# Ten products of zeros on the tensor engine, ahead of four waits in the tail of a GRU and expert block

## The chip, the cores and the metric

The kernel runs on all 8 NeuronCores of one Trainium2 chip. Each core computes its own half of one batch entry, and no core waits for another. The metric is the device time in microseconds of the slowest core, so one late core sets it. The two runs of the kernel before took 86.22 and 87.58 us, median 86.9 us.

## What is computed

The reference takes x of 4 x 1024 tokens with 128 features and applies two gated residual blocks. Biases and the small modulation product are left out of this cut:

```python
h = _layernorm(x) * (1 + ca) + sa
x_in, x_skip = silu(h @ W1 + b1), silu(h @ W2 + b2)          # 128 -> 512
z, h_tilde = sigmoid(x_in @ Wz + bz), x_in @ Wh + bh         # 512 -> 512
h_t = (1 - z_t) * h_{t-1} + z_t * h_tilde_t                  # scan over the tokens
x = x + ga * ((x_skip + h) @ Wo + bo)                        # 512 -> 128
h = _layernorm(x) * (1 + cb) + sb
x_attn = _layernorm(h, ln_g, ln_b) @ attn_w + attn_b + h
y = gelu(x_attn @ w1[e] + b1[e]) @ w2[e] + b2[e]             # expert e by block of 256 tokens
x = x + gb * gelu(y @ next_w + next_b)
```

## The kernel before

Every product is made of fp16 parts: a weight and a moving operand are each split into a high and a low part, and three products (high x high, low x high, high x low) are added up in PSUM. A core holds 8 tiles of 128 tokens; the last four are its own, the first four only feed the scan. The first four tiles are one group of 512 columns. The core's own four tiles go through in three parts, `PARTS`: part 0 has tiles 0 and 1, part 1 has tile 2, part 2 (`LAST`) has tile 3.

The order on every engine is written out by hand, and an engine goes through its list in that order, so an instruction that waits holds up all behind it. The tensor engine (PE) runs the wide products of the GRU (lines 919, 920 and 923, the helper `product`) up to about 65 us. Then comes what is called the tail here. Its head on PE, in order:

- `output_block(1, j)`: the output product of part 1, four planes j, six products of 128 columns in every two planes (lines 1036 and 1040).
- `turn_h2(0)`, `next_bias_product()`, `residual_start()`: two transposes of the normalised tiles of part 0, one narrow product, and one product that starts the accumulation of part 2.
- `output_block(2, 0)` and `output_block(2, 1)`: each has two high products (line 1036), a wait for the low half `s_lo` from GpSimd, and a low product (line 1040).
- `attention(0)`: waits for `h2T_lo` from VectorE (DVE); six products (line 1064).
- `output_block(2, 2)` and `output_block(2, 3)`.
- `attention_turn(0)`: two transposes of `xa` (line 1074), which wait for DVE.
- `turn_h2(1)`: one transpose (line 1054).
- `expand_high(0, 0)`: the first products of the expert for part 0 (lines 1086 and 1087), which wait for `xa_hi` from ScalarE (ACT).

From there PE has the experts of all three parts, the last products (lines 1128 and 1133), and then ACT, DVE and one DMA finish the output. The result of one step of this chain feeds the next one on another engine.

`bank[0]` is a bank of PSUM. It holds the output product of part 0 until DVE's `residual1(0)` (line 647), which counts up `s_x1`, has read it. After that nothing writes it until `expand_high(0, 0)`, whose products start it anew. `keep_busy(psum, count)` exists before the change: `count` products of a 128x128 block of zeros with 512 columns of zeros (line 928). It is used three times in the first 9 us, 15 products in all.

Of the kernel before, what the change touches and what calls it, by code (L numbers as in the profile page):

```python
# [46 lines left out]
LAST = len(PARTS) - 1  # L47
# [30 lines left out]
def build_program():  # L78
# [12 lines left out]
    with ExitStack() as ctx:  # L91
# [3 lines left out]
        def sem(name):  # L95
            return ctx.enter_context(nc.semaphore(name))

        bank = [ctx.enter_context(nc.psum_tensor(f"bank{i}", [P, N], F32)) for i in range(8)]
# [100 lines left out]
        s_o_psum, s_x1, s_last_x1, s_u2 = sem("s_o_psum"), sem("s_x1"), sem("s_last_x1"), sem("s_u2")  # L199
# [13 lines left out]
        def part_cols(p):  # L213

            return slice(PARTS[p].start * P, PARTS[p].stop * P)
# [7 lines left out]
        def expert(p):  # L223

            return PARTS[p].start // SLOT_TILES
# [6 lines left out]
        def tile_cols(i):  # L232
            return slice(i * P, (i + 1) * P)

        def plane(j):
            return slice(j * P, (j + 1) * P)
# [679 lines left out]
        def _(pe):  # L916
# [8 lines left out]
            def keep_busy(psum, count):  # L925

                for _ in range(count):
                    nc.tensor.matmul(psum[:], zeros[:, 0:P], zeros[:], start=True, stop=True)  # L928
# [97 lines left out]
            def output_block(p, j):  # L1026
                if j == 0:
                    if p == 0:
                        pe.wait_ge(s_w_lo["wo"], 1)
                        pe.wait_ge(s_b, J)  # L1030
                pe.wait_ge(s_s_hi[j], p + 1)
                psum = [out_bank[p][:, tile_cols(i - PARTS[p].start)] for i in PARTS[p]]
                at = [tile_cols(i) for i in PARTS[p]]
                for k, w in enumerate((w_hi, w_lo)):
                    for i in range(len(PARTS[p])):
                        nc.tensor.matmul(psum[i], s_hi[:, j, at[i]], w["wo"][:, j], start=(j, k, i) == (0, 0, 0) and p < LAST,
                                         stop=False)
                pe.wait_ge(s_s_lo[p][j], 1)
                for i in range(len(PARTS[p])):
                    mm = nc.tensor.matmul(psum[i], s_lo[:, j, at[i]], w_hi["wo"][:, j], start=False,  # L1040
                                          stop=j == J - 1 and i == len(PARTS[p]) - 1)
                if j == J - 1:
                    mm.then_inc(s_o_psum, 1)

            def residual_start():

                pe.wait_ge(s_xg, PT)
                pe.wait_ge(s_b, J * (LAST + 1) + 3)
                nc.tensor.matmul(out_bank[LAST][:, 0:D], ident64[:], xg[:, PT - 1], start=True, stop=False)

            def turn_h2(p):
                for i in PARTS[p]:
                    pe.wait_ge(s_h2, i + 1)
                    mm = nc.tensor.transpose(turn_bank[p][:, tile_cols(i - PARTS[p].start)], h2[:, i], ident[:])
                mm.then_inc(s_h2T_psum, 1)

            def attention(p):

                pe.wait_ge(s_h2T_lo, p + 1)
                psum = [turn_bank[p][:, tile_cols(i - PARTS[p].start)] for i in PARTS[p]]  # L1060
                passes = ((h2T_hi, w_hi), (h2T_hi, w_lo), (h2T_lo, w_hi))
                for k, (v, w) in enumerate(passes):
                    for i in range(len(PARTS[p])):
                        mm = nc.tensor.matmul(psum[i], v[:, tile_cols(PARTS[p].start + i)], w["wa"][:, 0],
                                              start=k == 0 and i == 0, stop=k == 2 and i == len(PARTS[p]) - 1)
                mm.then_inc(s_attn_psum, 1)

            def attention_turn(p):

                if p == LAST:  # L1070
                    pe.wait_ge(s_last_x1, 1)
                for i in PARTS[p]:
                    pe.wait_ge(s_xa, i + 1)
                    mm = nc.tensor.transpose(attend_bank[p][:, tile_cols(i - PARTS[p].start)], xa[:, i], ident[:])
                mm.then_inc(s_xa_psum, 1)

            def expand_high(p, pair):

                n = f"up{expert(p)}"
                if pair == 0:  # L1080
                    pe.wait_ge(s_xa_hi, p + 1)
                    if p == 0:
                        pe.wait_ge(s_x1, 2)
                for j in (2 * pair, 2 * pair + 1):
                    first = p != 1 or j == 2 * pair
                    nc.tensor.matmul(up_bank[p][j], w_hi[n][:, 0, plane(j)], xa_hi[:, part_cols(p)], start=first, stop=False)  # L1086
                    nc.tensor.matmul(up_bank[p][j], w_lo[n][:, 0, plane(j)], xa_hi[:, part_cols(p)], start=False, stop=False)  # L1087

            def expand_low(p, pair):
                if pair == 0:  # L1090
                    pe.wait_ge(s_xa_lo, p + 1)
                for j in (2 * pair, 2 * pair + 1):
                    final = p != 1 or j == 2 * pair + 1
                    nc.tensor.matmul(up_bank[p][j], w_hi[f"up{expert(p)}"][:, 0, plane(j)], xa_lo[:, part_cols(p)],  # L1094
                                     start=False, stop=final).then_inc(s_up_psum, 1)
# [40 lines left out]
            def next_bias_product():  # L1136

                pe.wait_ge(s_w_lo["wo"], 1)
                pe.wait_ge(s_b, J)
                nc.tensor.matmul(bank[3][:, 0:POSTS], raw["wn"][:, 0], cols[:, C_EB2:C_EB2 + POSTS], start=True, stop=True  # L1140
                                 ).then_inc(s_next_bias_psum, 1)
# [48 lines left out]
            for j in range(J):  # L1190
                output_block(0, j)
# [6 lines left out]
            for j in range(J):  # L1198
                output_block(1, j)
            turn_h2(0)  # L1200
            next_bias_product()
            residual_start()
            for j in range(2):
                output_block(2, j)
            attention(0)
            for j in range(2, 4):
                output_block(2, j)
            attention_turn(0)
            turn_h2(1)
            expand_high(0, 0)  # L1210
            expand_low(0, 0)
            attention(1)
# [104 lines left out]
```

## Time and profile before

| | us |
|---|---|
| two runs | 86.22 and 87.58, median 86.9 |
| the profiled execution, its own time | 87.29 |
| its span on the slowest core (core 6) | 85.8 |
| spans of the eight cores | 83.0 to 85.8 |
| PE busy, core 6 | 75.1 (88% of the span) |
| DVE busy | 67.6 (79%) |
| ACT busy | 45.8 (53%) |
| GpSimd busy | 32.3 (38%) |
| by die, median span | 83.6 and 84.1 |

The busy time of a product in these rows runs to its modelled end, so queued products overlap: how long a product holds the engine is read from the distance of starts. The tail can be read on any core, and the eight cores run the same list of instructions.

### The profile page before, as it was taken

To read this page: it belongs to the slowest core of one execution; us is meant where nothing else is said; L and a number is where in the kernel's file an instruction comes from. 1 tells how busy PE (TensorE), PEld (TensorE's weight loads), DVE (VectorE), ACT (ScalarE), POOL (GpSimd) and SP (SyncE) were. 2 spreads that over 40 slices of the span, in tenths; PEclk is the share of its full clock that TensorE was granted. 3 is DMA by queue.
4 is the path that set the end of the run, shared out by engine and by line. 5 is a ranking of instruction groups with operands and counts; after the bars stand their busy time and mean duration, and the time that the engine had idled before them with its cause. 6 is when DMAs were issued, how large, how long until landed. Compare 5 with 4: busy or idle time off the path is not lost.

```text
span 85.8 us, 2151 instructions; the slowest of 8 cores (83.0 to 85.8 us)
## 1 busy us (share of the span) xinstructions
PE 75.1 (88%) x612; PEld 50.3 (59%) x612; DVE 67.6 (79%) x188; ACT 45.8 (53%) x107; POOL 32.3 (38%) x53
## 2 busy tenths in 40 slices
PE   1997649489999999999999999999999668999950
PEld 0354116234444454444488888999999544789730
DVE  2184862999999998999998049969999999649950
ACT  0604525659999901993007611592479313559840
POOL 4045178928049950000000002354166557453500
PEclk9999999999999999999999999999999985559995
DMA  0879999997100000000000000000000000000012
GB/s 0 217 200 209 225 331 388 225 302 248 61 4 0 0 0 0 0 0 0 0 8 0 0 0 4 0 11 0 0 8 0 0 0 4 0 8 0 4 61 61
DMA packets 3467, 5.52 MB, mean 64 GB/s; under 512 B 512, under 2 KB 1792, under 8 KB 3456
## 3 DMA queue, kind: packets, MB, share of 16 engines
q1 hardware_dynamic: 3024, 5.06, 20.6%
q10 hardware_dynamic: 432, 0.33, 1.3%
q8 instruction: 5, 0.08, 0.3%
q14 instruction: 6, 0.05, 0.2%
HBM read 5.13 MB, written 0.26 MB: 63 GB/s over the span
## 4 chain that ended last, share of the span: by engine, by line
PE 61%; DVE 14%; issue 10%; DMA 7%; SPq 1%; POOL 1%; ACT 1%; DVEq 0%; ACTq 0%
PE bank L923 14%; PE bank L920 14%; PE bank L919 14%; DMA x_all<-x 7%; PE bank L1104 3%; PE bank L956 2%; DVE hs L631 2%; PE bank L1086 2%; DVE bb L613 2%; PE bank L1087 2%; DVE stats L559 2%; PE bank L1094 2%; DVE xm_lo L597 2%; POOL rstd L312 1%; PE bank L1109 1%
## 5 line engine op out<-in xcount | busy, mean ns | idle before, releaser
L324 POOL TENSOR_TENSOR s_lo<-wh_raw,s_hi 128x128 f16<-128x128 f32 (+1 forms) x10 | 6.1, 608 | 27.6 <-ACT s_hi L447 27.6
L923 PE MATMUL bank<-xin_lo,wh_hi 128*128 128x128 f16 (+2 forms) x64 | 15.9, 272 | 0.0
L919 PE MATMUL bank<-xin_hi,wh_hi 128*128 128x128 f16 (+2 forms) x64 | 15.9, 272 | 0.0
L920 PE MATMUL bank<-xin_hi,wh_lo 128*128 128x128 f16 (+2 forms) x64 | 15.9, 272 | 0.0
L923 PE MATMUL bank<-xin_lo,wz_hi 128*128 128x128 f16 (+2 forms) x64 | 15.9, 272 | 0.0
L919 PE MATMUL bank<-xin_hi,wz_hi 128*128 128x128 f16 (+2 forms) x64 | 15.9, 272 | 0.0
L920 PE MATMUL bank<-xin_hi,wz_lo 128*128 128x128 f16 (+2 forms) x64 | 15.9, 272 | 0.0
L434 ACT ACTIVATE z<-bank,cols_sb 128x128 f32<-128x128 f32 (+2 forms) x16 | 7.6, 474 | 8.3 <-PE bank L923 8.3
L312 POOL TENSOR_TENSOR rstd<-var_eps,minus_half 128x2 f32<-128x2 f32 (+1 forms) x10 | 7.2, 721 | 9.9 <-DVE var_eps L570 9.9
L613 DVE SCALAR_TENSOR_TENSOR bb<-bank,bh,z 128x128 f32<-128x128 f32 (+2 forms) x16 | 7.4, 463 | 3.4 <-PE bank L923 3.4
L447 ACT ACTIVATE s_hi<-wh_raw 128x128 f16<-128x128 f32 (+1 forms) x12 | 4.0, 345 | 7.9 <-DVE wh_raw L639 7.9
L318 POOL TENSOR_TENSOR xin_lo<-hs,xin_hi 128x512 f16<-128x512 f32 x4 | 6.4, 1633 | 3.5 <-ACT xin_hi L418 3.5
L436 ACT ACTIVATE a<-bank,minus_bz 128x128 f32<-128x128 f32 (+2 forms) x16 | 7.6, 475 | 0.0
L919 PEld LDWEIGHTS bank<-xin_hi,wz_hi 128*128 128x128 f16 x64 | 6.3, 98 | 2.2
L923 PEld LDWEIGHTS bank<-xin_lo,wh_hi 128*128 128x128 f16 x64 | 6.3, 98 | 2.1
L923 PEld LDWEIGHTS bank<-xin_lo,wz_hi 128*128 128x128 f16 x64 | 6.3, 98 | 2.1
L919 PEld LDWEIGHTS bank<-xin_hi,wh_hi 128*128 128x128 f16 x64 | 6.3, 98 | 2.1
L920 PEld LDWEIGHTS bank<-xin_hi,wh_lo 128*128 128x128 f16 x64 | 6.3, 98 | 2.1
L920 PEld LDWEIGHTS bank<-xin_hi,wz_lo 128*128 128x128 f16 x64 | 6.3, 98 | 2.1
L928 PE MATMUL bank<-zeros 128*128 128x512 f16 x15 | 5.4, 511 | 1.9 <-DVE zeros L771 1.9
L551 DVE SCALAR_TENSOR_TENSOR wh_lo<-wh_raw,wh_hi 128x512 f16<-128x512 f32 x4 | 6.3, 1644 | 0.0
L463 ACT ACTIVATE xin<-bank,cols_sb 128x128 f32<-128x128 f32 (+1 forms) x12 | 4.3, 405 | 2.9 <-PE bank L1094 2.9
(155 smaller groups left out, 176.4 us busy)
## 6 DMA issues: line engine op xcount, KB each, us to landing
wz_raw<-wz SPq DMA_DIRECT2D x2, 512.0 KB, 9.1
wh_raw<-wh SPq DMA_DIRECT2D x2, 512.0 KB, 11.8
w_raw<-w SPq DMA_DIRECT2D x2, 256.0 KB, 6.1
up_raw<-up SPq DMA_DIRECT2D x2, 256.0 KB, 10.7
dn_raw<-dn SPq DMA_DIRECT2D x2, 256.0 KB, 11.0
x_all<-x SPq DMA_DIRECT2D x1, 256.0 KB, 6.3
wmod_sb<-wmod SPq DMA_DIRECT2D x1, 256.0 KB, 6.5
wo_raw<-wo SPq DMA_DIRECT2D x1, 256.0 KB, 10.9
```

What stands on the lines that cost most here:

```text
L312: nc.gpsimd.tensor_tensor(rstd[n][:, at], var_eps[n][:, at], minus_half[:, 0:len(tiles)], ALU.pow).then_inc(s_rstd[n], 1)
L318: nc.gpsimd.tensor_tensor(xin_lo[:, j, N:], xin_plane(1, j), xin_hi[:, j, N:], ALU.subtract).then_inc(s_xin_lo1, 1)
L324: nc.gpsimd.tensor_tensor(s_lo[:, j, at], s32[:, j, at], s_hi[:, j, at], ALU.subtract).then_inc(s_s_lo[p][j], 1)
L434: nc.scalar.activation(z[:, j, at], gate_bank(grp, j), ACT.Sigmoid, scale=UNSCALE, bias=cols[:, C_BZ + j:C_BZ + j + 1]).then_inc(s_z, 1)
L436: nc.scalar.activation(a[:, j, at], gate_bank(grp, j), ACT.Sigmoid, scale=-UNSCALE, bias=minus_bz[:, j:j + 1]).then_inc(s_a, 1)
L463: nc.scalar.activation(dst[:, j, at], up_bank[p][j], ACT.Gelu, scale=UNSCALE, bias=cols[:, C_EB1 + J * expert(p) + j:C_EB1 + J * expert(p) ...
L551: nc.vector.scalar_tensor_tensor(out=w_lo[n][:, at], in0=(source or raw[n])[:, at], scalar=WSCALE, in1=w_hi[n][:, at], op0=ALU.mult, op1=A ...
L613: nc.vector.scalar_tensor_tensor(out=bb[:, j, at], in0=hidden_bank(grp, j), scalar=bh64[:, j:j + 1], in1=z[:, j, at], op0=ALU.add, op1=ALU ...
L919: nc.tensor.matmul(psum, w_hi[n][:, block, w_cols], v_hi, start=first, stop=False)
L920: nc.tensor.matmul(psum, w_lo[n][:, block, w_cols], v_hi, start=False, stop=False)
L923: return nc.tensor.matmul(psum, w_hi[n][:, block, w_cols], v_lo, start=False, stop=final)
L928: nc.tensor.matmul(psum[:], zeros[:, 0:P], zeros[:], start=True, stop=True)
```

## The change

```diff
                         nc.tensor.matmul(psum[i], s_hi[:, j, at[i]], w["wo"][:, j], start=(j, k, i) == (0, 0, 0) and p < LAST,
                                          stop=False)
+                if (p, j) == (LAST, 1):
+                    keep_busy(bank[0], 3)
                 pe.wait_ge(s_s_lo[p][j], 1)
...
             residual_start()
+            pe.wait_ge(s_x1, 1)
             for j in range(2):
                 output_block(2, j)
+            keep_busy(bank[0], 3)
             attention(0)
             for j in range(2, 4):
                 output_block(2, j)
+            keep_busy(bank[0], 2)
             attention_turn(0)
             turn_h2(1)
+            keep_busy(bank[0], 2)
             expand_high(0, 0)
```

Ten products of zeros are added on PE, in four groups of 3, 3, 2 and 2, each in front of a product that waits for another engine. They write `bank[0]`, and a wait for `s_x1` guards it. Nothing reads what they write. No other engine's list changes, and nothing is removed or moved.

On PE, at the second plane of `output_block(2, ...)` and at `attention(0)`, the list before stands so (from the second plane's high products, `s_hi`, on):

```order
461 L1036 MATMUL bank<-wo_hi,s_hi 128x128 [waits s_s_hi_1]
462 L1036 MATMUL bank<-wo_lo,s_hi 128x128
463 L1040 MATMUL bank<-wo_hi,s_lo 128x128 [waits s_s_lo_2_1]
464 L1064 MATMUL bank<-wa_hi,h2T_hi 128x128 [waits s_h2T_lo]
465 L1064 MATMUL bank<-wa_hi,h2T_hi 128x128
```

and the list of the change, in which lines 1040 and 1064 have become 1042 and 1066:

```order
461 L1036 MATMUL bank<-wo_hi,s_hi 128x128 [waits s_s_hi_1]
462 L1036 MATMUL bank<-wo_lo,s_hi 128x128
463 L928 MATMUL bank<-zeros 128x512 x3
464 L1042 MATMUL bank<-wo_hi,s_lo 128x128 [waits s_s_lo_2_1]
465 L928 MATMUL bank<-zeros 128x512 x3
466 L1066 MATMUL bank<-wa_hi,h2T_hi 128x128 [waits s_h2T_lo]
```

Three products of zeros stand ahead of the low product that waits for GpSimd's `s_lo`, and three ahead of the first product that waits for DVE's `h2T_lo`. On PE again, at `attention_turn(0)`, `turn_h2(1)` and `expand_high(0, 0)`, before:

```order
473 L1040 MATMUL bank<-wo_hi,s_lo 128x128 [waits s_s_lo_2_3]
474 L1074 MATMUL bank<-ident,xa 128x128 [waits s_xa] x2
475 L1054 MATMUL bank<-ident,h 128x128 [waits s_h2]
476 L1086 MATMUL bank<-xa_hi,up_hi 128x256 [waits s_xa_hi,s_x1]
477 L1087 MATMUL bank<-xa_hi,up_lo 128x256
```

and in the change, where 1074, 1054 and 1086 have become 1076, 1056 and 1088:

```order
475 L1042 MATMUL bank<-wo_hi,s_lo 128x128 [waits s_s_lo_2_3]
476 L928 MATMUL bank<-zeros 128x512 x2
477 L1076 MATMUL bank<-ident,xa 128x128 [waits s_xa] x2
478 L1056 MATMUL bank<-ident,h 128x128 [waits s_h2]
479 L928 MATMUL bank<-zeros 128x512 x2
480 L1088 MATMUL bank<-xa_hi,up_hi 128x256 [waits s_xa_hi,s_x1]
```

Two stand ahead of the transposes of `xa`, and two between the transpose of `h2` and the expert's first product.

## Rows read from the trace of the kernel before

**Rows 1.** The page: busy tenths of PE and its clock in 40 slices.

```profile
PE   1997649489999999999999999999999668999950
PEclk9999999999999999999999999999999985559995
```

**Rows 2.** All cores: span and mean granted TensorE clock.

```profile
core 1: 84.5 us, clock 0.978
core 2: 83.9 us, clock 0.996
...
core 6: 85.8 us, clock 0.949
```

**Rows 3.** Stretches of core 6: length, busy (x instructions) by engine, PEclk, DMA, GB/s.

```profile
68.00:70.00 2.00, 1.04 (x13) 0.78 (x13) 2.00 (x11) 0.51 (x2) 1.09 (x3) 1.00 0.00 0
70.00:72.00 2.00, 1.43 (x6) 0.79 (x6) 1.99 (x12) 0.83 (x3) 1.14 (x3) 0.54 0.01 4
74.00:76.00 2.00, 2.00 (x12) 1.47 (x11) 1.37 (x7) 1.21 (x5) 1.18 (x2) 0.50 0.00 0
76.00:78.00 2.00, 2.00 (x23) 1.88 (x21) 1.36 (x4) 0.92 (x4) 0.67 (x1) 0.76 0.03 8
```

**Rows 4.** Stretches, the same columns: core 2, whose clock stayed full.

```profile
68.00:70.00 2.00, 0.80 (x12) 0.71 (x13) 2.00 (x11) 0.51 (x2) 1.09 (x3) 1.00 0.00 0
70.00:72.00 2.00, 1.29 (x10) 0.69 (x8) 1.99 (x11) 0.74 (x3) 1.14 (x3) 1.00 0.01 4
```

**Rows 5.** Timeline of PE, core 6: start, us, engine, line, operation, [idle before <-releaser].

```profile
65.77 0.22 PE L1036 MATMUL bank<-wo_hi,s_hi 128*128 128x128 f16 x1
...
67.51 0.22 PE L1036 MATMUL bank<-wo_lo,s_hi 128*128 128x128 f16 x1
68.29 0.22 PE L1040 MATMUL bank<-wo_hi,s_lo 128*128 128x128 f16 x1 [0.57 <-POOL s_lo L324]
69.18 0.27 PE L1064 MATMUL bank<-wa_hi,h2T_hi 128*128 128x128 f16 x2 [0.67 <-DVE h2T_lo L700]
...
69.79 0.22 PE L1040 MATMUL bank<-wo_hi,s_lo 128*128 128x128 f16 x1
70.29 0.70 PE L1074 MATMUL bank<-ident,xa 128*128 128x128 f32 x2 [0.28 <-DVE xa L693]
71.00 0.45 PE L1054 MATMUL bank<-ident,h 128*128 128x128 f32 x1
71.73 0.37 PE L1086 MATMUL bank<-xa_hi,up_hi 128*128 128x256 f16 x1 [0.28 <-ACT xa_hi L455]
...
82.60 0.22 PE L1133 MATMUL bank<-y_lo,wn_hi 128*128 128x128 f16 x1
```

**Rows 6.** Timeline of PE on core 2, the same columns: head, fourth wait and end.

```profile
66.00 0.22 PE L1036 MATMUL bank<-wo_hi,s_hi 128*128 128x128 f16 x1
...
71.24 0.30 PE L1054 MATMUL bank<-ident,h 128*128 128x128 f32 x1 [0.16 <-DVE h L676]
71.82 0.27 PE L1086 MATMUL bank<-xa_hi,up_hi 128*128 128x256 f16 x1 [0.28 <-ACT xa_hi L455]
...
80.82 0.22 PE L1133 MATMUL bank<-y_lo,wn_hi 128*128 128x128 f16 x1
```

**Rows 7.** Timeline of core 1: head and end of its tail.

```profile
65.76 0.22 PE L1036 MATMUL bank<-wo_hi,s_hi 128*128 128x128 f16 x1
...
81.42 0.22 PE L1133 MATMUL bank<-y_lo,wn_hi 128*128 128x128 f16 x1
```

**Rows 8.** Products of zeros at the start of core 6, as its timeline has them.

```profile
1.87 3.56 PE L928 MATMUL bank<-zeros 128*128 128x512 f16 x8 [1.87 <-DVE zeros L771]
...
8.00 1.03 PE L928 MATMUL bank<-zeros 128*128 128x512 f16 x4
```

**Rows 9.** The same products on core 2 by their line: duration ns min/median/max.

```profile
L928 PE MATMUL bank<-zeros x15: 376/380/631, 1.9 to 8.5; 128*128 128x512 f16 x15
```

**Rows 10.** Timeline of DVE on core 6: the read of the bank that is written.

```profile
59.68 0.42 DVE L647 SCALAR_TENSOR_TENSOR x<-bank,xg 128x256 f32<-128x256 f32 x1
```

## The prediction

> **What bounds the kernel now.** I read the page first. From the 10th to the 31st slice PE is busy for nine tenths or more, then come two slices at 6 tenths, the second of them with the clock already at 8 tenths, and behind it three slices at 5 tenths of the clock [rows 1]. The thin part is the head of the tail, where PE waits for other engines; the low clock is what follows it.
>
> Next the view of all cores, because the slowest one is the time. Core 6 has 85.8 us at a mean clock of 0.949; core 2 has 83.9 us at 0.996 [rows 2]. So the slowest core is not the one with the most work (all have the same list) but the one whose clock was low for longest.
>
> Third, the stretches. On core 6 the clock is full from 68 to 70, 0.54 from 70 to 72, 0.50 up to 76 and 0.76 from 76 to 78 [rows 3]: it fell to the 1.2 GHz level shortly after 70 and returned shortly before 77. Before the fall PE had worked 1.04 us of 2.00. Core 2 worked even less in the same stretch, 0.80 and then 1.29 us, and stayed at the full level throughout [rows 4]. So a thin stretch of this size is a risk that some cores lose and others don't; the rows don't show what draws the lot. Cores 1 and 6 lost it, core 2 kept it [rows 2].
>
> Fourth, what the fall costs, from the timelines. I measure the tail from the first product of `output_block(1, 0)` to the last product of all. Core 2 with a full clock: 66.00 to 80.82, 14.82 us [rows 6]. Core 6: 65.77 to 82.60, 16.83 us [rows 5], so 2.01 us more. Core 1, which was at the low level for about half as long (mean clock 0.978 [rows 2]): 65.76 to 81.42, 15.66 us [rows 7], 0.84 us more. While the clock is low PE is busy without a gap (2.00 of 2.00 us from 74 to 76 [rows 3]), so what it loses by the clock goes straight into the end.
>
> Within the head of the tail, PE is held by four waits, before the low product (0.57 us idle by GpSimd's `s_lo`), before `attention(0)` (0.67 by DVE's `h2T_lo`), before the transposes of `xa` (0.28 by DVE) and before `expand_high(0, 0)` (0.28 by ACT) [rows 5]. There the other engines set the pace, not PE.
>
> **The change, part by part.** It removes and moves nothing. It adds one guard wait and ten products.
>
> The guard: `s_x1` reaches 1 when DVE's line 647 is done, which starts at 59.68 and takes 0.42 [rows 10]. PE comes to the wait after 65.77 [rows 5], over 5 us later. Cost 0; cover would have to shrink by 5 us.
>
> The price of a product of zeros at the full level: four of them take 1.03 us from first start to last end, and one alone takes 0.38 at its median, so the distance of starts is (1.03 - 0.38) / 3 = 0.22 us [rows 8, 9]. At the low level eight take 3.56 and one alone at most 0.63: (3.56 - 0.63) / 7 = 0.42 us [rows 8, 9].
>
> Does it fit in front of each wait? A product of 128 columns holds the engine 0.06 us; PE is free from the last start plus that.
> - First wait: free from 67.51 + 0.06 = 67.57 to 68.29, 0.72 us. Three products need 0.65. Spare 0.07.
> - Second: 68.29 + 0.06 = 68.35 to 69.18, 0.83 us. Need 0.65. Spare 0.18.
> - Third: 69.79 + 0.06 = 69.85 to 70.29, 0.44 us. Two products need 0.43. Spare 0.01 [rows 5].
> - Fourth, on core 2 since core 6 is at the low level by then: the transpose starts at 71.24. I take 0.11 us for it, an estimate: twice the 0.06 of an fp16 product, since it is of 32 bits. So 71.35 to 71.82, 0.47 us [rows 6]. Need 0.43. Spare 0.04.
>
> At the full level all ten are hidden under the waits, by margins of 0.01 to 0.18 us. The results that other engines wait for (transposes, the last low product) stand ahead of their group, so none of them comes later by it. What is not certain is whether the waiting product starts in the same instant as before when the engine has only just been freed. The bound from below is 0. From above, I allow each of the last two waits, which lie on the path that ends last, a weight load of 0.1 us, an estimate of twice an fp16 product's hold, since the load of the waiting operand may not lie beside the last product of zeros: 0.2 us. I take 0.1 in all. The first two waits are not at the end of the chain by themselves; DVE's `xa` follows `attention(0)`, whose wait has 0.18 to spare.
>
> What the ten do for the clock: they put 10 x 0.22 = 2.2 us of work into a stretch of four microseconds in which PE waited. From 67.57 to 71.82 only a residue of the idle time is left (0.07 + 0.18 + 0.01 + 0.04, with the seams). That products of zeros count as work for the clock the start of the kernel shows: core 6 streams nothing else of size from 1.87 to 5.43, 0.42 us apart, and at 8.00 their distance is 0.22 [rows 8]. With the stretch filled, PE is as busy there as in the forty microseconds before it, in which no slice shows a low clock [rows 1]. I expect every core to keep the full level to the end of its last product.
>
> A rule of the Trainium skill stands against the change. "TensorE: Matmul & The Clock Gate", section "Why this matters for your kernels", ties the lower clock to idle gaps that are several times longer than any wait here; by it waits of 0.3 to 0.7 us would not cost the clock, and filling them would give nothing but the risk below. The rows say otherwise so far: the clock fell behind exactly this stretch, with no longer gap before it [rows 3, 5].
>
> **The sum.** The profiled execution took 87.29 us with a span of 85.8 on core 6, so 1.5 us lie around the span. Core 6 without its fall: 85.8 - 2.0 = 83.8. Core 1: 84.5 - 0.8 = 83.7. Core 2 has nothing to gain: 83.9 [rows 2]. The slowest is then core 2 with 83.9, and 83.9 + 1.5 + 0.1 for late starts = 85.5 us. That is 1.8 us under the profiled execution's 87.29 (2.1%), but 1.4 us under the median of 86.9 (1.6%). The two other times fit the same picture: 86.22 less one short fall (0.84) is 85.4, and 87.58 less a long one (2.01) is 85.6. The time of before is therefore a mixture of executions in which the worst late core fell once or for twice as long, and what goes away is this mixture.
>
> **The rivals.**
> - *Clock kept everywhere* (the forecast): 85.5, its own range 85.0 to 86.0. For it: without their falls cores 1, 2 and 6 lie within 0.2 us of each other. Chance 0.76.
> - *A fall is left on a late core*: the fill comes too late or too thin for a core whose lot is bad, for instance because the thin stretch before `output_block(2, 0)` (the transposes, a product of two columns) is not filled, or because zeros count less than data. One short fall costs 0.84: 83.8 + 0.84 + 1.5 + 0.1 = 86.2. For it: in core 6 the clock stayed low through 70 to 76 although PE was busy all the time from 72 on [rows 3], so busyness by these rows is not all that counts. Chance 0.14.
> - *The clock falls all the same, and the zeros then cost* (the side of slower, and what the page's rule would make of it): once the level is 1.2 GHz, two zeros need 0.84 in front of a wait. In front of the fourth wait core 6 has 71.00 + 0.22 (the transpose at the low level, twice the estimate above) = 71.22 to 71.73, 0.51 us [rows 5], so 0.33 us are added to the path; if the fall comes before 69.85, the third wait too, 0.84 - 0.44 = 0.40. 87.29 + 0.33 = 87.6, with both 88.0. It decides from the point where the clock is low ahead of 71 on the core that is last. Against it: it needs the zeros not to hold the clock, while at the start they raise it. Chance 0.10.
>
> **How the numbers follow.** Likeliest 85.5. From below: nothing starts late (0.1 less), and the latest core reaches its tail 0.4 us earlier than core 2 did here; the heads of the tail at 65.76, 65.77 and 66.00 [rows 5 to 7] make the first 0.2 of that plausible, and twice as much is my allowance. So the low end is 85.0. From above: to leave out no more than 2 in 10 the range takes in the remaining single fall, 86.2, with 0.2 for late starts: 86.4. A measurement of this kernel can tell about 2% from no change. Faster by over 2% means under 85.2 against 86.9; that is the low end of the forecast's own range, or a before that draws more long falls: 0.24. Slower by over 2% is over 88.6, beyond even the third case's 88.0: 0.03. Within 2%: 0.73.
>
> **What would show it.** In the profile after: PEclk 1.00 on all eight cores in every stretch from 60 us to the last product; a tail of 14.8 to 15.0 us on every core; spans up to 84.0, the slowest one a core with a late front rather than a low clock; ten products of line 928 between 67.5 and 71.8 at 0.22 us each; the waiting products at the same distances from the tail's head as before (2.5, 3.4, 4.5 and 5.8 us), or up to 0.1 later. A stretch with 0.50 behind the zeros, or zeros 0.42 apart, would prove the second or third case. The waiting products 0.2 us or more late at a full clock would mean the fit of the third and fourth group was misjudged.

## The result, and the profile after

The changed kernel takes 85.67 us at the median of 19 runs, the kernel before 86.92 us of 18 runs on the same chip. The ratio is 0.9905, 95% interval 0.9878 to 0.9931: faster by about 1%, clear of noise, and inside the 2% that the forecast called no change. (The ratio leaves out the slowest executions of both kernels: of the change one of 95.76 us, in which the four cores of one die had mean clocks of 0.84 to 0.91, and of the kernel before executions whose slowest core, wherever its clock is listed, had a mean clock of 0.93 to 0.95, so it lies nearer to 1 than the ratio of the medians, 85.67 / 86.92 = 0.986.) The forecast was 85.5 us.

The page after, the same rows as [rows 1] with the span's line. Its slowest core is core 3.

```profile
span 84.0 us, 2172 instructions; the slowest of 8 cores (82.6 to 84.0 us)
PE   1989547488999999999999999999999999999950
PEclk9999999999999999999999999999999999999999
```

Both features of [rows 1] are gone: the two slices at 6 tenths in PE's row and the 8, 5, 5, 5 in the clock's row. The view of all cores, which answers to [rows 2]:

```profile
core 3: 84.0 us, clock 0.998
...
core 7: 83.8 us, clock 0.978
```

Core 7 has the mean clock of a core that lost the level once. But it did not lose it in the tail. Its stretches (length, then busy time and instructions of PE, PEld, DVE, ACT, GpSimd, then PEclk) show where:

```profile
6.00:8.00 2.00, 1.04 (x5) 0.29 (x3) 1.61 (x9) 0.63 (x1) 1.74 (x4) 1.00 0.96 179
8.00:10.00 2.00, 1.94 (x6) 0.90 (x7) 1.62 (x12) 1.06 (x2) 0.14 (x1) 0.60 1.01 286
...
70.00:72.00 2.00, 1.84 (x13) 0.91 (x10) 1.99 (x11) 0.87 (x3) 1.13 (x3) 1.00 0.02 4
```

It fell in the start of the kernel, behind a stretch of 1.04 us of work in 2.00, and it is full at 70 to 72. It reached its tail at 65.87, before core 3, which had no such fall and came at 66.12. One core doesn't price an early fall: over all executions of the change under 90 us the 14 cores with a mean clock below 0.985 have a mean span of 83.9 us, the other 138 one of 83.5.

The stretches of core 3, the same columns, which answer to [rows 3] and [rows 4]:

```profile
68.00:70.00 2.00, 1.98 (x18) 0.89 (x16) 2.00 (x10) 0.51 (x2) 1.09 (x3) 1.00 0.00 0
70.00:72.00 2.00, 1.84 (x15) 0.93 (x13) 1.99 (x12) 0.63 (x2) 1.14 (x3) 1.00 0.01 4
...
76.00:78.00 2.00, 2.00 (x29) 1.67 (x27) 2.00 (x9) 1.90 (x8) 1.21 (x4) 1.00 0.03 8
```

PE works 1.98 and 1.84 us of 2.00 where core 6 had 1.04 and 1.43, and DVE's columns are as they were. The timeline of PE on core 3, which answers to [rows 5] and [rows 6] (start, us, engine, line, operation; the new lines are 1042, 1066, 1076, 1056 and 1088):

```profile
66.12 0.22 PE L1036 MATMUL bank<-wo_hi,s_hi 128*128 128x128 f16 x1
...
67.87 0.22 PE L1036 MATMUL bank<-wo_lo,s_hi 128*128 128x128 f16 x1
67.92 0.81 PE L928 MATMUL bank<-zeros 128*128 128x512 f16 x3
68.65 0.22 PE L1042 MATMUL bank<-wo_hi,s_lo 128*128 128x128 f16 x1
68.70 0.81 PE L928 MATMUL bank<-zeros 128*128 128x512 f16 x3
69.54 0.27 PE L1066 MATMUL bank<-wa_hi,h2T_hi 128*128 128x128 f16 x2
...
70.20 0.59 PE L928 MATMUL bank<-zeros 128*128 128x512 f16 x2
70.65 0.56 PE L1076 MATMUL bank<-ident,xa 128*128 128x128 f32 x2
71.36 0.30 PE L1056 MATMUL bank<-ident,h 128*128 128x128 f32 x1 [0.16 <-DVE h L676]
71.50 0.59 PE L928 MATMUL bank<-zeros 128*128 128x512 f16 x2
71.94 0.27 PE L1088 MATMUL bank<-xa_hi,up_hi 128*128 128x256 f16 x1
...
80.89 0.22 PE L1135 MATMUL bank<-y_lo,wn_hi 128*128 128x128 f16 x1
```

Measured from the tail's head at 66.12, the four waiting products start at 2.53, 3.42, 4.53 and 5.82 us. On core 2 before they stood at 2.53, 3.42, 4.53 and 5.82 as well. Seven of the eight cores agree with this within 0.02 us. Three zeros took 0.81 us with the last one's end, so (0.81 - 0.38) / 2 = 0.22 us each. The tail is 80.89 - 66.12 = 14.77 us. The tails of the other cores, read in the same way, are 14.72 to 14.79 us and one of 14.96 (core 1); before they were 14.76 to 14.82 on three cores, 15.66 to 15.85 on four and 16.83 on core 6.

Core 1 is the exception. Its last three waiting products come 0.21 us late, at 3.63, 4.74 and 6.03 us from its head at 65.59 (the first, at 2.43, is 0.10 early). The pair of scans on DVE ahead of them is longer there than on core 3 (1.07 against 0.85 us), and `attention(0)` still has to wait for DVE behind the zeros (core 1's lines first, then core 3's):

```profile
66.89 1.07 DVE L631 TENSOR_TENSOR_SCAN hs<-a,hs,bb 128x128 f32<-128x128 f32 x2
...
69.22 0.27 PE L1066 MATMUL bank<-wa_hi,h2T_hi 128*128 128x128 f16 x2 [0.33 <-DVE h2T_lo L700]
```

```profile
67.43 0.85 DVE L631 TENSOR_TENSOR_SCAN hs<-a,hs,bb 128x128 f32<-128x128 f32 x2
```

So on this core DVE was late, and not PE behind its zeros. Why the scans took longer on this one core is open.

### The profile page after: what moved, and what is told of

Same layout as the page of the kernel before. It is cut to its first block, busy times and chain, and to the rows that moved or that the text cites. A ratio compares the mean times of both kernels' runs of the same rounds, so it can differ in the third digit from the quotient of the medians.

```text
span 84.0 us, 2172 instructions; the slowest of 8 cores (82.6 to 84.0 us)
## 1 busy us (share of the span) xinstructions
PE 74.5 (89%) x622; PEld 48.7 (58%) x622; DVE 68.3 (81%) x188; ACT 45.8 (54%) x107; POOL 32.2 (38%) x53
## 4 chain that ended last, share of the span: by engine, by line
PE 60%; DVE 14%; issue 10%; DMA 8%; SPq 1%; ACT 1%; POOL 1%; DVEq 0%; ACTq 0%
PE bank L923 15%; PE bank L920 15%; PE bank L919 15%; DMA x_all<-x 8%; PE bank L956 2%; PE bank L1106 2%; DVE stats L559 2%; DVE hs L631 2%; DVE bb L613 2%; DVE xm_lo L597 2%; PE bank L1111 1%; POOL rstd L312 1%; DVE wh_raw L639 1%; PE bank L1096 1%; PE bank L1088 1%
## 5 line engine op out<-in xcount | busy, mean ns | idle before, releaser
L928 PE MATMUL bank<-zeros 128*128 128x512 f16 x25 | 8.1, 454 | 1.9 <-DVE zeros L771 1.9
L631 DVE TENSOR_TENSOR_SCAN hs<-a,bb 128x512 f32<-128x512 f32 x4 | 4.9, 1225 | 0.7 <-DVE bb L613 0.5
```

Of the source, the lines that this page charges most:

```text
L631: nc.vector.tensor_tensor_scan(hs[:, j, GROUPS[grp]], a[:, j, at], bb[:, j, at], state, ALU.mult, ALU.add).then_inc(s_scan, 1)
```

## The experiments

All kernels are variants of the changed one, and "before" was measured beside each set. "Lost in the tail" counts the cores of the profiled execution whose clock fell between the tail's head and its last product. The last column counts, over all its executions under 90 us, the cores with a mean clock below 0.985; an early fall as core 7 had it counts there too, so it is not 0 even for a good kernel. For the kernel before it has the three sets in which it was measured again. In all 38 of those executions the slowest core is one with a mean clock below 0.985; for the change it is in 3 of 19.

| kernel | zeros per wait | us, median | before | ratio (95%) | lost in the tail | clock below 0.985 |
|---|---|---|---|---|---|---|
| before | none | | | | 5 of 8 | 73 of 104, 97 of 144, 39 of 56 |
| change | 3, 3, 2, 2 | 85.67 | 86.92 | 0.9905 (0.9878 to 0.9931) | 0 | 14 of 152 |
| e_guard | none | 87.36 | 87.34 | 0.9998 (0.995 to 1.0047) | 3 | 50 of 80 |
| e_front6 | 3, 3, 0, 0 | 86.08 | 87.34 | 0.989 (0.9824 to 0.9957) | 0 | 6 of 32 |
| e_back4 | 0, 0, 2, 2 | 86.0 | 87.34 | 0.9883 (0.9814 to 0.9951) | 0 | 3 of 32 |
| e_short | ten of 128 columns | 86.18 | 87.34 | 0.9897 (0.9817 to 0.9977) | 1 | 6 of 32 |
| e_again | 3, 3, 2, 2 | 85.94 | 87.06 | 0.9891 (0.9831 to 0.9951) | 0 | 3 of 32 |
| e_over | 4, 4, 3, 3 | 86.0 | 87.06 | 0.9904 (0.9869 to 0.9938) | 0 | 5 of 72 |
| e_data | 3, 3, 2, 2, of data | 85.89 | 87.06 | 0.9896 (0.9836 to 0.9955) | 0 | 6 of 32 |
| e_g4 | 0, 0, 0, 2 | 86.88 | 87.06 | 0.999 (0.9941 to 1.004) | 6 | 51 of 88 |
| e_g3 | 0, 0, 2, 0 | 85.85 | 87.0 | 0.9862 (0.9804 to 0.992) | 0 | 3 of 32 |
| e_one | 1, 1, 1, 1 | 85.82 | 87.0 | 0.9856 (0.9788 to 0.9923) | 0 | 2 of 32 |

**The guard alone.**

```diff
             pe.wait_ge(s_x1, 1)
...
-            keep_busy(bank[0], 3)
-            keep_busy(bank[0], 2)
-            keep_busy(bank[0], 2)
```

and the three in `output_block` are gone too.

> Only the wait for s_x1 ahead of output_block(2, 0) is kept, none of the ten products of zeros. My theory (the zeros hold the clock, the wait costs nothing): the time of before, 86.9 us within 0.4, with tails of 15.7 us or more on the cores that lose the clock and 14.8 on those that keep it, and the low product of the second plane at 2.5 us from the tail's head as before. Rival (the gain came from the guard or from where the code lies): 85.7 us and a full clock on all eight cores.

Ratio 0.9998, with an interval of half a per cent to either side: no effect of the guard or of the place of the code is seen, and the gain is the zeros'. Its slowest core, core 0, shows the cost of one fall. From its stretches (columns as above) and its timeline:

```profile
70.00:72.00 2.00, 1.29 (x11) 0.70 (x8) 1.99 (x12) 0.65 (x3) 1.14 (x3) 1.00 0.01 4
72.00:74.00 2.00, 2.00 (x13) 1.36 (x13) 1.69 (x8) 1.29 (x5) 1.31 (x3) 0.57 0.00 0
```

```profile
66.09 0.22 PE L1036 MATMUL bank<-wo_hi,s_hi 128*128 128x128 f16 x1
...
82.30 0.22 PE L1133 MATMUL bank<-y_lo,wn_hi 128*128 128x128 f16 x1
```

Here the clock fell only after 72, and the tail is 16.21 us, 1.4 more than 14.8. Cores 1 and 4 fell shortly after 70 and have 15.84 and 15.68. So one fall costs 0.9 to 1.4 us, and more the later it comes: where the clock fell 4.8 to 5.0 us behind the head the tails are 15.66 to 15.68 us (cores 0, 1 and 4 of before, core 4 here), at 5.3 to 5.5 us they are 15.84 and 15.85 (core 1 here, core 7 of before), and at 6.2 us 16.21.

**Only the first two groups.**

```diff
-            keep_busy(bank[0], 2)
             attention_turn(0)
             turn_h2(1)
-            keep_busy(bank[0], 2)
             expand_high(0, 0)
```

> Only the first two groups (3 and 3 zeros) are kept. My theory (what counts is work in the thin stretch from 67.5 to 72 us as a whole): six zeros are 1.3 of the 2.2 us, so most cores keep the full level; 85.6 to 86.1 us, at most one core in eight with a tail over 15.2. Rival (the last two waits are where the clock is lost, since it fell between 69.4 and 70.6 on the cores of before): the falls stay as before, 86.9 us.

All eight tails are 14.73 to 14.79 us; the rival, that the clock is lost by the last two waits, is out.

**Only the last two groups.**

```diff
-                if (p, j) == (LAST, 1):
-                    keep_busy(bank[0], 3)
...
                 output_block(2, j)
-            keep_busy(bank[0], 3)
             attention(0)
```

> Only the last two groups (2 and 2 zeros) are kept. My theory: 0.9 of the 2.2 us of work are back, and they stand behind most of the falls of before (69.4 to 70.6 us in the cores' records; the third group starts at about 69.9). So the falls largely stay, and the zeros then hold PE 0.42 us each at the low level and delay the last two waits by 0.3 to 0.7: 86.5 to 87.5 us. Rival (these four alone hold the clock): 85.7 us, every tail 14.8.

My theory missed here. The four zeros hold the clock on all eight cores (tails 14.72 to 14.78 us), at 0.9883. Core 6 shows how thin the stretch in front of them may be. (The stretches are cut at fixed times, so how much of the thin part falls into 68 to 70 depends on when a core's tail begins; core 6 began at 66.54.)

```profile
68.00:70.00 2.00, 0.76 (x8) 0.41 (x7) 2.00 (x9) 0.86 (x4) 0.87 (x2) 1.00 0.00 0
70.00:72.00 2.00, 1.84 (x18) 1.24 (x19) 1.99 (x11) 0.28 (x1) 1.14 (x3) 1.00 0.00 0
```

**Ten short ones.**

```diff
+            def touch(psum, count):
+                for _ in range(count):
+                    nc.tensor.matmul(psum[:, 0:P], zeros[:, 0:P], zeros[:, 0:P], start=True, stop=True)
...
-                    keep_busy(bank[0], 3)
+                    touch(bank[0], 3)
```

and so at all four places.

> All ten products of zeros stand where they do in the change, but with 128 columns in place of 512, so each holds PE for 0.06 us and not 0.22: 0.56 us of work in all. My theory (the time that PE streams counts): most of the falls stay, 86.4 to 86.9 us, tails of 15.7 us on some cores. Rival (any product in each wait, a shorter unbroken idle stretch, is enough): 85.7 us and a full clock on all cores.

Again less is needed than I thought: seven of eight cores kept the clock. Core 3 lost it, with a tail of 15.86 us:

```profile
70.00:72.00 2.00, 1.84 (x9) 1.10 (x10) 1.99 (x12) 0.84 (x3) 1.12 (x3) 0.70 0.02 4
72.00:74.00 2.00, 2.00 (x13) 1.47 (x12) 1.37 (x7) 1.02 (x3) 0.85 (x2) 0.50 0.00 0
```

So 0.56 us of work in the waits already protects most cores, but not all; with 2.2 us none of the sixteen cores of the two profiled executions (change and e_again) was lost.

**The change again**, no edit.

> The changed kernel once more, as the yardstick for the others of this set and for the kernels with fewer zeros. My theory: 85.6 to 86.0 us, ratio to the kernel before 0.985 to 0.991, tails of 14.8 us and the full clock on all eight cores through the tail. Rival (the six- and four-zero kernels at 86.0 to 86.1 us are slower than the change, so all ten are needed): the change stays at 85.7 while before stays at 87.3, ratio 0.981.

0.9891, against 0.9905 in the first measurement. Against before the kernels with fewer zeros or shorter ones give 0.986 to 0.990, with intervals that overlap: what the change has beyond e_front6 or e_back4 can't be told from nothing.

**One zero more in each group.**

```diff
-                    keep_busy(bank[0], 3)
+                    keep_busy(bank[0], 4)
...
-            keep_busy(bank[0], 2)
+            keep_busy(bank[0], 3)
```

and so at the other two.

> One product of zeros more in each of the four groups (4, 4, 3, 3). My theory (a zero holds PE 0.216 us, and the spares in front of the waits are 0.07, 0.18, 0.01 and 0.04 us): the waiting products come late by 0.14, 0.18, 0.40 and 0.58 us, at 2.67, 3.60, 4.93 and 6.40 us from the tail's head; tails of 15.3 to 15.4 us at the full clock, time 0.6 us over the change, about 86.3. Rival (the groups have room that the starts don't show, since a waiting product needs its weights first): less than 0.2 us late, the change's time.

The timeline of PE on core 7, the slowest:

```profile
66.42 0.22 PE L1036 MATMUL bank<-wo_hi,s_hi 128*128 128x128 f16 x1
...
69.08 0.22 PE L1042 MATMUL bank<-wo_hi,s_lo 128*128 128x128 f16 x1
69.14 1.03 PE L928 MATMUL bank<-zeros 128*128 128x512 f16 x4
70.00 0.28 PE L1066 MATMUL bank<-wa_hi,h2T_hi 128*128 128x128 f16 x2
...
70.67 0.81 PE L928 MATMUL bank<-zeros 128*128 128x512 f16 x3
71.32 0.38 PE L1076 MATMUL bank<-ident,xa 128*128 128x128 f32 x2
71.83 0.30 PE L1056 MATMUL bank<-ident,h 128*128 128x128 f32 x1
71.97 0.81 PE L928 MATMUL bank<-zeros 128*128 128x512 f16 x3
72.62 0.27 PE L1088 MATMUL bank<-xa_hi,up_hi 128*128 128x256 f16 x1
...
81.36 0.22 PE L1135 MATMUL bank<-y_lo,wn_hi 128*128 128x128 f16 x1
```

The waiting products stand at 2.66, 3.58, 4.90 and 6.20 us from the head: late by 0.13, 0.16, 0.37 and 0.38. The first three are near what the fit said (0.14, 0.18 and 0.40), the fourth is not (0.58). And the tail is 14.94 us, 0.17 longer than on core 3 of the change, where 0.5 to 0.6 was expected; the time is 86.0 us against 85.94 for the change in the same set. DVE's rows show where the 0.17 comes from. Here are its `xa` ahead of the third wait and its last operation, first on this core, then on core 3 of the change:

```profile
70.62 0.61 DVE L693 SCALAR_TENSOR_TENSOR xa<-bank,rstd,h_biased 128x128 f32<-128x128 f32 x2
...
82.15 0.35 DVE L737 SCALAR_TENSOR_TENSOR result<-g,gates,bank 128x128 f32<-128x128 f32 x1 [0.29 <-ACT g L476]
```

```profile
70.15 0.61 DVE L693 SCALAR_TENSOR_TENSOR xa<-bank,rstd,h_biased 128x128 f32<-128x128 f32 x2
...
81.68 0.35 DVE L737 SCALAR_TENSOR_TENSOR result<-g,gates,bank 128x128 f32<-128x128 f32 x1 [0.26 <-ACT g L476]
```

From the head of the tail `xa` starts at 4.20 us against 4.03, and the last operation at 15.73 against 15.56: 0.17 late both times. So the delay that reaches the end is already in DVE before the third and the fourth wait. It is the one at `attention(0)`, the second wait, whose product feeds `xa`. The transpose of `h2` waits for DVE too and comes 0.17 late (5.41 against 5.24), whatever the third group did; the fourth wait is late by that and by its own extra zero. The 0.2 us that the last two waits are late beyond DVE's 0.17 do not reach the end. This is read from the rows; no run delays the second wait alone.

**Data in place of zeros.**

```diff
+                    nc.tensor.matmul(psum[:], w_hi["wh"][:, 0, 0:P], xin_hi[:, 0, 0:N], start=True, stop=True)
```

in all ten.

> The ten products take real data (a block of the high weights of wh and 512 columns of the high xin) in place of zeros; their result is unused as before. My theory (the length of the work counts, not the values): the same as the change within 0.2 us, tails of 14.8 us, clock full. Rival (the values count for the clock, by power): another clock on some cores or another time by more than 0.5 us.

85.89 against 85.94 us for the change in the same set, tails 14.71 to 14.79 us: the values don't matter.

**Only the fourth group.**

```diff
-            keep_busy(bank[0], 2)
             attention_turn(0)
             turn_h2(1)
             keep_busy(bank[0], 2)
```

and without the first two groups.

> Only the last group is kept, two zeros between turn_h2(1) and the expert's first product. It measures the third case of the prediction, zeros that run at the low level. My theory: cores whose clock falls before about 71 us still lose it, and there the two zeros hold PE 0.42 us each, so the expert's first product comes 6.1 to 6.3 us after the tail's head in place of 5.9, and the tail is up to 17.1 us; about 87.0 to 87.6 us. Rival (these two alone hold the clock as the four did): every tail 14.8 and 85.8 to 86.2 us.

The clock is lost on six of eight cores. Core 4, the slowest but for a tie, by its stretches and its timeline:

```profile
70.00:72.00 2.00, 1.56 (x12) 0.87 (x10) 1.99 (x12) 0.43 (x2) 1.14 (x3) 0.79 0.01 4
72.00:74.00 2.00, 2.00 (x11) 1.28 (x10) 1.24 (x6) 0.53 (x3) 1.38 (x3) 0.50 0.00 0
```

```profile
66.16 0.22 PE L1036 MATMUL bank<-wo_hi,s_hi 128*128 128x128 f16 x1
...
71.41 0.45 PE L1054 MATMUL bank<-ident,h 128*128 128x128 f32 x1 [0.16 <-DVE h L676]
71.65 1.06 PE L928 MATMUL bank<-zeros 128*128 128x512 f16 x2
72.50 0.42 PE L1086 MATMUL bank<-xa_hi,up_hi 128*128 128x256 f16 x1
...
82.15 0.22 PE L1133 MATMUL bank<-y_lo,wn_hi 128*128 128x128 f16 x1
```

Two zeros hold PE from 71.65 to 72.50, 0.42 us each at the low level, and the expert's first product starts at 6.34 us from the head, where the fallen cores 1, 4 and 6 of before have 5.94 to 5.96 and the fallen cores 0 and 7 of before 5.82. The tail is 15.99 us, against 15.66 to 15.68 on the cores without these zeros that fell at about the same place (core 1 of before, core 4 of e_guard). This is the third case of the prediction, made to happen: its price is 0.4 to 0.5 us at the wait and about 0.3 at the end. In the time this is not seen: the ratio is 0.999, and the interval reaches to 1.004. Four of the six cores fell before their zeros began, cores 6 and 7 while the two zeros ran.

**Only the third group**, as e_g4 but with the two zeros ahead of `attention_turn(0)` instead.

```diff
+            keep_busy(bank[0], 2)
             attention_turn(0)
             turn_h2(1)
-            keep_busy(bank[0], 2)
```

> Only the third group is kept, two zeros (0.43 us) ahead of the transposes of xa. With only the fourth group, as much work, six of eight cores lost the clock. Theory A (place decides: work must lie ahead of where the clock falls, 69.4 to 71.8 us, and the third group starts at about 70): fewer falls than with the fourth group, at most three cores of eight, 86.2 to 86.7 us. Theory B (only the amount decides): as many falls as with the fourth group, 86.9 us.

The same work, one wait earlier, and no core is lost: tails 14.76 to 14.79 us, 0.9862. Theory B is out by 0 against 6 cores of eight, and by 3 of 32 against 51 of 88 in the mean clocks. The stretches of core 2, whose span is the longest and whose tail begins at 66.48:

```profile
68.00:70.00 2.00, 0.76 (x9) 0.46 (x7) 2.00 (x10) 0.79 (x4) 0.94 (x2) 1.00 0.00 0
70.00:72.00 2.00, 1.84 (x17) 1.07 (x15) 1.99 (x12) 0.35 (x1) 1.14 (x3) 1.00 0.00 0
```

**One zero in each group.**

```diff
-            keep_busy(bank[0], 3)
+            keep_busy(bank[0], 1)
```

and so at all four places.

> One zero in each of the four groups, 0.87 us of work in all, as much as the last two groups alone (2 and 2), which held the clock on all cores. Theory A (an amount of this size is enough, spread or not): every tail 14.8 us, 85.9 to 86.1 us. Theory B (the back groups held it by their place): one to three cores lose the clock, 86.3 to 86.7 us.

In the profiled execution every tail is 14.75 to 14.78 us; the ratio is 0.9856. But that ratio rests on three of four executions. The other took 87.61 us, with core 6 at 86.1 us and a mean clock of 0.975. No trace of it was kept, so whether that core lost the clock in its tail is open, and four single zeros are not shown to be enough. No variant beats the change beyond its interval; e_g3 does with two zeros what the change does with ten. Its evidence is thinner, though: one profile and four runs.

## Why the prediction was right, and where a step missed

**The bound and the price of the falls.** Right. The loss of before is a matter of cores that fall to 1.2 GHz behind the head of the tail. e_guard has the same time and the same falls as before without the zeros, and every kernel without falls has tails of 14.7 to 15.0 us. One term was mis-sized: one fall was priced at 0.84 us from core 1 alone, and the runs show 0.9 to 1.4, by how late it comes (core 0 of e_guard).

One reading behind it was wrong. The prediction says that core 2 worked even less than core 6 from 68 to 70, 0.80 against 1.04 us. The two cores began their tails at 66.00 and 65.77, so the same two microseconds hold different parts of the list. From 1.7 to 4.1 us behind its head each did the same work, 1.16 and 1.17 us of 2.40 (core 6 of before, then core 2):

```profile
67.47:69.87 2.40, 1.16 (x16) 0.86 (x15) 2.40 (x13) 0.62 (x3) 1.49 (x3) 1.00 0.00 0
67.70:70.10 2.40, 1.17 (x16) 0.88 (x15) 2.40 (x13) 0.62 (x3) 1.50 (x3) 1.00 0.00 0
```

So the core that fell and the core that did not had equal work in front of the fall, and the amount of work doesn't tell them apart.

**The guard costs nothing.** Right as far as it can be seen: 0.9998 (0.995 to 1.0047).

**The fit in front of the waits.** Right at 0.22 us a zero: on seven of eight cores no waiting product moved by more than 0.02 us, on core 1 DVE was late, and one zero more made the first three late by 0.13, 0.16 and 0.37 us. The allowance of 0.1 us for late starts was too much; on those seven cores it measured 0. The transpose of `h2` holds PE 0.14 us (71.36 to 71.50) and not the 0.11 of my estimate, so the fourth group has next to no spare. And the path was wrong. The prediction put the last two waits on the path that ends last and left the first two out. At the full clock it is the other way round for the second and the fourth: in e_over DVE carries the 0.17 us from `attention(0)` to the end, and what the last two waits lose beyond it is gone by then. This error touches the sum only in its 0.1 for late starts.

**The clock is kept everywhere.** Right in the two profiled executions: 16 of 16 cores keep it through the tail. The reason given with it was too coarse. I took it that the whole thin stretch has to be filled. e_g3 shows that two zeros, 0.43 us, in front of the third wait do it, with nothing added to the stretch before them. The same two one wait later leave six of eight cores to fall. The change's other eight zeros are cover without a measured effect.

**The rivals.** A fall left on a late core did not come: the slowest core of after is core 3, with the latest of the heads (66.12) and a full clock. The clock falling all the same did not come either; e_g4 shows its price, 0.4 to 0.5 us at the fourth wait where I had 0.33. The rule of the Trainium skill ("TensorE: Matmul & The Clock Gate", section "Why this matters for your kernels"), by which it takes idle gaps much longer than these to bring the low clock, does not agree with this trace: the longest idle entry among the four waits was 0.67 us [rows 5], the clock fell, and two products in one of the waits prevented it.

**The sum.** 85.5 forecast, 85.67 measured. The profiled execution of after took 85.57 us with a span of 84.0, the forecast's 83.9 + 0.1, but by luck to that tenth: no start came late on that core, and its head stood at 66.12 us in place of 66.00. In the other executions under 90 us the slowest span of after is 83.7 to 84.6. In 16 of 19 that core has a mean clock of 0.99 or more, so the front sets it; in three it has 0.974 to 0.976, and whether those fell early or in the tail no trace shows. The gain looked larger from the profiled execution (87.29 to 85.5) than from the median, since that execution had drawn the long fall; that was said, and the ratio of 0.99 is what is left when typical executions are compared.

## What to carry to other kernels

When the cores of one program differ in span with the same instruction list, look at the granted clock by stretch before looking at any engine's work; the slowest core may simply have drawn a fall behind a thin stretch of PE. If PE waits there anyway, a few products of zeros into a free bank cost nothing that could be measured here, provided their number times 0.22 us (512 columns, full level) stays under the wait as read from starts. Put them ahead of the point where the clock falls, not behind it, and measure with one group at a time: two at the right wait did here what ten did.

## What the runs showed of the hardware that I had not expected

- The clock fell behind waits of 0.3 to 0.7 us, with PE at work 1.04 of 2.00 us before it [rows 3], and 0.43 us more work in front of the third wait kept it on all eight cores of the profiled execution (e_g3).
- With the same 0.43 us in front of the fourth wait six cores of eight fell (e_g4), against five of eight and three of eight without any (before, e_guard). What decides for a single core stays open: a core that fell and one that did not had done the same work up to there.
- Products of zeros and of data are alike: 85.94 and 85.89 us.
- A fall costs more the later it comes in the tail, 0.9 us at 4.8 us behind the head and 1.4 us at 6.2.
